# Three changes at once: message layers in packs, 16-bit token places, raw expert weights landing where their low parts go

**Trace summary.** How to read it: one execution, slowest core, us unless ns; L and a number is a source line. 1 busy time by engine, 2 the same in 40 slices (tenths; PEclk the granted TensorE clock), 3 DMA queues, 4 the chain that set the end, 5 groups by cost and what they waited for, 6 DMA issues and landing times.

```text
span 4191.8 us, 61860 instructions
## 1 busy us (share of the span) xinstructions
PE 3903.0 (93%) x19097; PEld 3097.8 (74%) x19098; DVE 2589.1 (62%) x3861; ACT 1784.3 (43%) x2835; POOL 615.5 (15%) x1116
## 2 busy tenths in 40 slices
PE   5899996879948999999999999999999999999999
PEld 4688884544427878787887888878888778777877
DVE  5377674235665765766557555776557466777673
ACT  4211111110014554655546444665446355666563
POOL 0000000000002222122112221222222112221221
PEclk8999998989969999999999999999999999999999
DMA  2001001012126875868668666887668578888884
GB/s 80 28 24 29 21 23 46 0 34 93 61 79 211 276 248 175 287 223 281 204 209 294 217 217 205 286 294 228 218 216 267 167 246 282 279 294 294 276 294 117
DMA packets 216775, 767.46 MB, mean 183 GB/s; under 512 B 23922, under 2 KB 27370, under 8 KB 216562
## 3 DMA queue, kind: packets, MB, share of 16 engines
q1 hardware_dynamic: 184158, 648.15, 43.0%
q0 software_dynamic: 32544, 118.38, 12.5%
HBM read 699.05 MB, written 67.39 MB: 183 GB/s over the span
## 4 chain that ended last, share of the span: by engine, by line
issue 41%; DMA 18%; POOL 6%; POOLq 5%
DMA out<-late,idx 18%; POOL late L1640 3%; POOLq L1639 2%; POOL meta L1632 2%; POOL meta L1634 1%; POOLq L1635 1%; POOLq L1631 1%; POOLq L1660 1%; POOLq L1629 1%; POOL meta L1628 0%; POOLq L1653 0%; POOLq L1658 0%; POOLq L1663 0%; POOLq L1656 0%; POOL wpart L1626 0%
## 5 line engine op out<-in xcount | busy, mean ns | idle before, releaser
L1402 PE MATMUL ps<-whi,xT 128*128 128x512 f32 x5136 | 1629.2, 392 | 2.1 <-DVE xT L1558 2.1
L1542 DVE TENSOR_TENSOR wlo<-late,whi 128x1024 fp32r<-128x1024 f32 x1152 | 1348.4, 1220 | 159.8 <-ACT whi L1466 157.4
L1466 ACT ACTIVATE whi<-late 128x1024 fp32r<-128x1024 f32 x1152 | 1152.2, 1059 | 376.3 <-DMA late<-in_weights 201.1
L1402 PEld LDWEIGHTS ps<-whi,xT 128*128 128x128 f32 x5136 | 965.5, 188 | 201.8 <-issue 2.5
L1402 PE MATMUL ps<-wlo,xT 128*128 128x512 f32 x2568 | 1000.5, 390 | 0.0
L1421 PE MATMUL ps<-whi,hxT 128*128 128x512 f32 x2568 | 689.9, 398 | 0.0
L1566 DVE TENSOR_TENSOR late<-ps,late 128x256 f32<-128x256 f32 x321 | 134.9, 422 | 699.6 <-ACT late L1480 652.7
L1402 PEld LDWEIGHTS ps<-wlo,xT 128*128 128x128 f32 x2568 | 483.3, 188 | 97.2
L1421 PEld LDWEIGHTS ps<-whi,hxT 128*128 128x128 f32 x2568 | 466.4, 188 | 86.7
L1480 ACT ACTIVATE late<-ps 128x256 f32<-128x256 f32 x321 | 122.5, 382 | 597.6 <-PE ps L1402 590.9
L1421 PE MATMUL ps<-wlo,hxT 128*128 128x512 f32 x1284 | 345.3, 391 | 0.0
(11 more groups left out here) (252 smaller groups left out, 3940.2 us busy)
## 6 DMA issues: line engine op xcount, KB each, us to landing
late<-in_weights SPq DMA_DIRECT2D x1152, 512.0 KB, 5.5
arena<-in_wqkv SPq DMA_DIRECT2D x48, 256.0 KB, 2.7
arena<-in_x POOLq DMA_DIRECT2D x10, 500.0 KB, 9.3
out<-arena SPq DMA_DIRECT2D x10, 500.0 KB
xn<-arena SPq DMA_DIRECT2D x10, 500.0 KB
arena<-in_wout SPq DMA_DIRECT2D x1, 4096.0 KB, 21.0
late<-in_rows SPq DMA_DIRECT2D x1, 2800.0 KB
arena<-in_x SPq DMA_DIRECT2D x6, 448.0 KB
```

Of the source, the lines that this page charges most:

```text
L1402: mm = nc.tensor.matmul(m.ps[:, i, :], m.xT[a][:, c, :], m.third[i][b][:, c, :], start=(c == 0 and (a, b) == PARTS[0]), stop=(c == DC - 1 ...
L1466: nc.scalar.activation(piece(m.whi, q), m.raw[q % RAW], ACT.Copy).then_inc(hi_done, 1)
L1542: nc.vector.tensor_tensor(piece(m.wlo, q), m.raw[q % RAW], piece(m.whi, q).bitcast(F32), ALU.subtract).then_inc(lo_done, 1)
```

**Old kernel.**

| what | value |
|---|---|
| timed, median of 3 | 4192.21 us |
| profiled execution, its own time | 4193.64 us |
| span of the profile | 4191.8 us |
| granted TensorE clock, mean | 0.974 |
| PE / PE loads / DVE / ACT / POOL busy | 93 / 74 / 62 / 43 / 15 % |
| first to last gate-and-up matmul (experts) | 1269.4 to 4172 us |
| two thirds of gate and up of a block (48 matmuls), start to next transpose | 2005.85 to 2016.74 us: 10.9 us |
| silu of a third (ACT L1480), mean | 382 ns, 321 times |
| product with up (DVE L1566), mean | 422 ns, 321 times |
| low part of a piece (DVE L1542), mean | 1220 ns, 1152 times |
| one-hot of places (DVE L1548), mean | 1488 ns, 110 times |
| DMA rate, 1 us slices 2028 to 2045 us | 156 to 422 GB/s, 10 of the 17 over 360 |
| scale of the down result (ACT L1511), mean | 680 ns, 214 times |

**Task.**

```python
# graph network, the part that matters here
for i in range(N_LAYERS):                       # 3
    agg = segment_sum(h[src], dst, num_segments=n)
    z = h + agg                                 # the kernel: (adj + I) @ h, h is 1250 x 256
    z = relu(z @ layer_Wa[i] + layer_ba[i])
    z = z @ layer_Wb[i] + layer_bb[i]
    z = relu(layernorm(z, layer_ng[i], layer_nb[i]))
    h = h + z
...
# experts: 64 of them, each token goes to its best 8
scores = softmax(x @ gate_w.T)
topk_w, topk_ids = top_k(scores, 8); topk_w = topk_w / topk_w.sum(-1)
g = ragged_dot(sorted_tokens, w_gate.T, group_sizes)   # 1024 -> 768
u = ragged_dot(sorted_tokens, w_up.T, group_sizes)
out = ragged_dot(silu(g) * u, w_down.T, group_sizes)   # 768 -> 1024
y = sum over the 8 of out * topk_w
```

**Patch.** The loads of the message weights are issued ahead of the broadcast of the bias and scale rows, and TensorE waits for them only at the Wa product. Each message layer is done in packs of 3, 4 and 3 tiles instead of two halves; ScalarE copies the Wb results out of PSUM, and VectorE's normalisation takes fewer passes. The table of token places is int16 instead of float32. For the experts, pieces 0 to 5 still have the six raw buffers (one each, no ring); pieces 6 to 17 land in `wlo` itself, each where its low part will stand, so their loads wait until TensorE has read the old low part: pieces 6 and 7 for the second third of the last block of the expert, 8 to 11 for its third third, 12 to 17 for its down product. Pieces 0 to 5 of the expert after the next are issued in between.

```diff
--- before.py
+++ after.py
@@ -198,6 +198,8 @@
     m.den = m.ekey[:, :, :].rearrange("p a b -> p (a b)")[:, 0:418]
     m.h = sb("h", [P, T, DB])
     m.raw = [late[:, i * PIECE:(i + 1) * PIECE] for i in range(RAW)]
+    m.landing = m.raw + [nc.alloc_sbuf_tensor_at(f"landing{q}", [P, PIECE], F32, offset=arena_at + 4 * (WCOLS + q * PIECE))[:, :]
+                         for q in range(RAW, PIECES)]
     at = RAW * PIECE
     m.xg = late[:, at:at + D]
     m.ex = late[:, at + D:at + D + F]
@@ -236,7 +238,7 @@
     m.mprev = small(T + 1, E, dt=BF16)
 
     hs = m.h[:, :, :].rearrange("p t f -> p (t f)")
-    m.place = hs[:, 0:T * E].rearrange("p (t e) -> p t e", t=T)
+    m.place = hs[:, 0:T * E // 2].bitcast(I16).rearrange("p (t e) -> p t e", t=T)
     m.sel = hs[:, T * E:4 * T * E].bitcast(BF16).rearrange("p (t e k) -> p t e k", t=T, e=E)
     m.cnt = small(8, E)
     m.tabp = sb("tabp", [P, 2, 2], I32)
@@ -262,13 +264,13 @@
         xn2 = nc.dram_tensor("xn2", [N + PADROWS, D], F32, kind="Internal").ap()
         tabd = nc.dram_tensor("tabd", [2 * P, 2], I32, kind="Internal").ap()
         w = Names()
-        w.raw_in = [ctx.enter_context(nc.semaphore(f"raw_in{i}")) for i in range(RAW)]
+        w.raw_in = [ctx.enter_context(nc.semaphore(f"raw_in{i}")) for i in range(PIECES)]
         w.w1_in, w.w2_in, w.rows_in, w.cols_in, w.gatew_in, w.made = (
             ctx.enter_context(nc.semaphore(n)) for n in ("w1_in", "w2_in", "rows_in", "cols_in", "gatew_in", "made"))
         normalise(nc, m, w, x, cols, rows, w1, w2)
         encode(nc, m, w, srcT, dstT, dst)
-        attention(nc, m, w, wqkv, rows)
-        messages(nc, m, w, wa, wb)
+        attention(nc, m, w, wqkv)
+        messages(nc, m, w, wa, wb, rows)
         combine(nc, m, w, x, wd1, wd2, wout, gatew, xn2, out)
         route(nc, m, w, tabd, weights)
         experts(nc, m, w, weights, xn2, out)
@@ -570,7 +572,7 @@
                                         ALU.add).then_inc(h_kept, 1)
 
 
-def attention(nc, m, w, wqkv, rows):
+def attention(nc, m, w, wqkv):
 
 
     NS = len(SPANS)
@@ -875,12 +877,6 @@
         widened = ctx.enter_context(nc.semaphore("widened"))
         block = ctx.enter_context(nc.Block())
 
-        @block.sync
-        def _(sp):
-            for a, b in ((0, EVEN), (EVEN, TP)):
-                sp.dma_start(m.rows[a:b, DB:ROWLEN],
-                             rows[:, DB:ROWLEN].to_broadcast([b - a, ROWLEN - DB])).then_inc(w.rows_in, 16)
-
         @block.scalar
         def _(act):
             for s in range(HT):
@@ -900,8 +896,10 @@
                 nc.vector.tensor_tensor(d, d, m.ident[0:TP, 0:TP], ALU.add)
 
 
-def messages(nc, m, w, wa, wb):
+def messages(nc, m, w, wa, wb, rows):
     NS = len(SPANS)
+    PACKS = ((0, 3), (3, 7), (7, 10))
+    NP = len(PACKS)
     with ExitStack() as ctx:
         def sem(name):
             return ctx.enter_context(nc.semaphore(name))
@@ -915,27 +913,30 @@
         def _(sp):
             sp.dma_start(m.wab[:, 0:LAYERS * BC, :], wa.rearrange("l (c p) n -> p (l c) n", p=P)).then_inc(w_in, 16)
             sp.dma_start(m.wab[:, LAYERS * BC:, :], wb.rearrange("l (c p) n -> p (l c) n", p=P)).then_inc(w_in, 16)
+            for a, b in ((0, EVEN), (EVEN, TP)):
+                sp.dma_start(m.rows[a:b, DB:ROWLEN],
+                             rows[:, DB:ROWLEN].to_broadcast([b - a, ROWLEN - DB])).then_inc(w.rows_in, 16)
 
         @block.tensor
         def _(pe):
-            pe.wait_ge(w_in, 32)
             for i in range(LAYERS):
 
 
-                for g, half in ([(g, 0) for g in range(4)] + [(g, 1) for g in range(4)]
-                                + [(g, half) for g in range(4, G) for half in range(2)]):
+                for g, pack in ([(g, p) for p in range(NP) for g in range(4)]
+                                + [(g, p) for g in range(4, G) for p in range(NP)]):
                     f, s = groups[g]
                     at, n = SPANS[s]
                     k = 2 * G * i + g
-                    if k >= 4 and half == 0:
+                    if k >= 4 and pack == 0:
                         pe.wait_ge(kept, k - 3)
                     if i and g == 0:
-                        pe.wait_ge(h_ready, 2 * i - 1 + half)
-                    for c in range(half * HT, (half + 1) * HT):
+                        pe.wait_ge(h_ready, NP * (i - 1) + pack + 1)
+                    for c in range(*PACKS[pack]):
                         mm = nc.tensor.matmul(m.ps[:, k % 4, 0:n], m.h[0:TP, c, f * P:(f + 1) * P],
                                               m.adjT[0:TP, c, at:at + n], start=(c == 0), stop=(c == T - 1))
-                    if half:
+                    if pack == NP - 1:
                         mm.then_inc(mm_done, 1)
+                pe.wait_ge(w_in, 32)
                 for g, (f, s) in enumerate(groups):
                     at, n = SPANS[s]
                     k = 2 * G * i + G + g
@@ -957,6 +958,19 @@
         @block.scalar
         def _(act):
             for i in range(LAYERS):
+                def keep_zz(pack):
+                    for t in range(*PACKS[pack]):
+                        k = T * i + t
+                        act.wait_ge(zz_done, k + 1)
+                        if i:
+                            act.wait_ge(h_ready, NP * (i - 1) + pack + 1)
+                        nc.scalar.activation(m.zz[0:TP, t, :], m.ps[0:TP, 4 + k % 4, 0:DB], ACT.Copy).then_inc(zz_kept, 1)
+
+                def root(pack):
+                    v = slice(*PACKS[pack])
+                    act.wait_ge(var_ready, NP * i + pack + 1)
+                    nc.scalar.activation(m.rs[0:TP, v], m.ve[0:TP, v], ACT.Sqrt).then_inc(root_done, 1)
+
                 for g, (f, s) in enumerate(groups):
                     at, n = SPANS[s]
                     k = 2 * G * i + g
@@ -968,22 +982,22 @@
                     act.wait_ge(mm_done, k + 1)
                     nc.scalar.activation(m.aT[:, f, at:at + n], m.ps[:, k % 4, 0:n], ACT.Relu,
                                          bias=col(m, "ba", i * BC + f)).then_inc(kept, 1)
-                for half in range(2):
-                    v = slice(half * HT, (half + 1) * HT)
-                    act.wait_ge(var_ready, 2 * i + half + 1)
-                    nc.scalar.activation(m.rs[0:TP, v], m.ve[0:TP, v], ACT.Sqrt).then_inc(root_done, 1)
+                keep_zz(0)
+                keep_zz(1)
+                root(0)
+                keep_zz(2)
+                root(1)
+                root(2)
 
         @block.vector
         def _(dve):
             dve.wait_ge(w.rows_in, 48)
             for i in range(LAYERS):
-                for half in range(2):
-                    a, b = half * HT, (half + 1) * HT
-                    for t in range(a, b):
-                        k = T * i + t
-                        dve.wait_ge(zz_done, k + 1)
-                        nc.vector.tensor_tensor(m.zz[0:TP, t, :], m.ps[0:TP, 4 + k % 4, 0:DB], row(m, "bb", i, DB),
-                                                ALU.add).then_inc(zz_kept, 1)
+                for pack, (a, b) in enumerate(PACKS):
+                    z = m.zz[0:TP, a:b, :]
+                    dve.wait_ge(zz_kept, T * i + b)
+                    nc.vector.tensor_tensor(z, z, row(m, "bb", i, DB).unsqueeze(1).to_broadcast([TP, b - a, DB]),
+                                            ALU.add)
                     dve.drain()
                     for t in range(a, b):
                         nc.vector.bn_stats(m.zstats[0:TP, t, :], m.zz[0:TP, t, :])
@@ -991,16 +1005,15 @@
                     for t in range(a, b):
                         nc.vector.bn_aggr(m.mv[0:TP, 2, t, :], m.zstats[0:TP, t, :])
                     dve.drain()
-                    inverse_root(nc.vector, var_ready, root_done, 2 * i + half + 1, m.mv[0:TP, 2, a:b, 1],
+                    inverse_root(nc.vector, var_ready, root_done, NP * i + pack + 1, m.mv[0:TP, 2, a:b, 1],
                                  m.ve[0:TP, a:b], m.rs[0:TP, a:b], m.nt[0:TP, a:b])
                     for t in range(a, b):
-                        nc.vector.tensor_scalar(m.zz[0:TP, t, :], m.zz[0:TP, t, :], m.mv[0:TP, 2, t, 0:1],
-                                                m.rs[0:TP, t:t + 1], ALU.subtract, ALU.mult)
+                        nc.vector.scalar_tensor_tensor(m.zz[0:TP, t, :], m.zz[0:TP, t, :], m.mv[0:TP, 2, t, 0:1],
+                                                       row(m, "ng", i, DB), ALU.subtract, ALU.mult)
                     dve.drain()
-                    z = m.zz[0:TP, a:b, :]
-                    nc.vector.tensor_tensor(z, z, row(m, "ng", i, DB).unsqueeze(1).to_broadcast([TP, HT, DB]), ALU.mult)
-                    dve.drain()
-                    nc.vector.tensor_tensor(z, z, row(m, "nb", i, DB).unsqueeze(1).to_broadcast([TP, HT, DB]), ALU.add)
+                    for t in range(a, b):
+                        nc.vector.scalar_tensor_tensor(m.zz[0:TP, t, :], m.zz[0:TP, t, :], m.rs[0:TP, t:t + 1],
```

(48 more changed lines are left out.)

**Outcome.** The kernel now needs 10.1% more time.

The change made the kernel slower: 4609.85 us against 4192.21 us (medians of three runs each, 4607.98 to 4634.33 and 4191.2 to 4193.42), a ratio of 1.1014 with a 95% interval of 1.0958 to 1.1071. That is 417.6 us more.

What follows compares the result with a forecast made beforehand. The prediction took the experts, where TensorE all but never stops, to fill most of the span. Late loads there, plus 95 to 260 us, and message layers, minus 25, made plus 70 to 235: 4340 us, range 4245 to 4440.

Steps and rivals of the forecast that it cites:

- the wait at each change of expert: Experts: TensorE loses 2 to 3.6 us at each of 63 changes, 126 to 227 us, of which 61.8 were lost already.
- Message layers: Before the experts: minus 15 us as first matmuls no longer wait for weights, minus 10 from packs and fewer passes.
- Int16 places: Table of token places: shortens work that nothing waits for, worth 0 to 2 us.
- The landing of pieces 12 to 17: Experts: loads issued only after the down product; the sixth piece lands 9.5 to 10.8 us after it.
- The five steps: Experts: 1.25 to 1.5 us for each piece landing after the first, at some 350 to 420 GB/s.
- TensorE's waits: Experts: 126 to 227 us at a new block's first transpose, and 30 to 95 at the last third of h.
- The chain from the start of the next block's first matmul to the transpose: Experts: landing, rounding, scaling, silu, product and hand-overs take 13 to 14.5 us; TensorE asks after 10.9.
- The old wait: Experts before the change: 61.8 us in 51 pieces, all put at the transpose of a new block's first third.
- its strongest case for a faster kernel: Experts: loads land faster and early loads remove the old 61.8 us; about 4150 us; faster by over 0.2% given 0.06.

**Why the prediction was wrong.**

The prediction had the direction, and the late loads as the reason, and forecast 4340 us with a range of 4245 to 4440; the kernel took 4609.85. Two terms of its sum failed: the lower clock after a wait was left out, and the wait at each change of expert was too small.

**The main cause of the outcome.** Pieces 6 to 17 of the next expert's weights land in the place of the low parts that TensorE is still reading, so their loads start only when TensorE has finished with them; ScalarE and VectorE convert them in program order ahead of work that TensorE waits for, and TensorE stands still. With the old loads put back, and the rest of the change kept, the kernel took 4168.2 us: all of the loss, 442 us, is in the loads. With only pieces 12 to 17 held until the down product's end it took 4526.3, with only 6 to 11 held until TensorE's thirds 4410.8. With every load as in the change, and only the conversions moved behind the next block's silu and behind the last third of h, it took 4316.5: two thirds of the loss go with that order. Why the rest stays is open. Lack of DMA time is not the main cause: in the 28 experts of one block, which leave the DMA engines least time to spare (busy 0.99 in one of them before the change), the change cost 4.4 us each over the old loads (34.2 against 29.7 from scaling to scaling), and in the 35 others 8.8 us (66.6 against 57.8).

**Message layers, right.** The forecast was 15 us from the weights' place on the queue and 10 from the packs of tiles. The first matmul came 16.9 us earlier, the stage after the layers started 28.4 us earlier (903.04 against 931.43), and the experts 32.5 us earlier; with the old loads put back the whole kernel took 28 us less than the kernel before beside it. The forecast of 25 was a little small.

**Int16 places, right in size.** They were to bring 0 to 2 us by shorter work that nothing waits for. The one-hot operation, which reads them, did not get shorter (1492 ns where it took 1488), so nothing of the time is seen to come from them.

**The landing of pieces 12 to 17, a little short.** The sixth piece was to land 9.5 to 10.8 us after the down product, from 3.3 us for the first and 1.25 to 1.5 for each of the others. In the change of expert shown, ScalarE took it up 10.4 us after its group's issue; over all 63 it was 11.3 us on average (10.0 to 12.4). The five steps were right, 1.44 us each, but the first piece came after 4.1 us: the forecast had used the shortest landing of the rows it read. The rate behind the steps was 350 to 420 GB/s. The Trainium skill, page "DMA: Bandwidth & Descriptors", section "Where 436 GB/s comes from", gives about 358 GB/s as one core's half of what a stack of HBM delivers, and says that this binds transfers between HBM and SBUF. From 2105.0 to 2112.5 us after the change, with one core at work, the DMA engines moved 411 to 413 GB/s. The measurement decides: one core alone went beyond that share over these 7.5 us.

**TensorE's waits, undersized.** The prediction put the two kinds of wait at 156 to 322 us in all (126 to 227 at the first transpose, 30 to 95 at the last third of h). They are 272.5 and 82.9 us, 355 together, against 61.8 before. The second lies inside its range; the first is 45 us over the upper end, 4.3 us a change of expert instead of 2 to 3.6. The chain from the start of the next block's first matmul to the transpose was forecast at 13 to 14.5 us and took 15.5 on average. Of the 1.0 us over the upper end, 0.7 is the later landing; the rest arises in the 28 experts of one block, where ScalarE's first silu and VectorE's product started 0.4 and 0.3 us later than in the others. So the wait was 4.9 us into an expert of one block and 3.9 into the others. Whether the expert before had one block or more made no difference (4.4 and 4.3 us), so nothing shows a wait that carries over into the next. In the whole expert stage TensorE stood still for 293.7 us more; with the 32.5 us of the earlier start taken off, that alone gives 4453 us.

**The old wait, misread.** The prediction took all 61.8 us of the old wait for the transpose of a block's first third, and in its strongest case for a faster kernel, 4150 us, the early loads of pieces 0 to 5 removed it. Only a third of it stood there. The other two thirds (43 of the 64 us of the whole expert stage) stood at the transpose of the last third, in the experts of one block, as in the last of these rows of the kernel before, which are one block's three transposes:

```profile
1472.92 0.44 PE L1411 MATMUL ps<-ident,late 128*128 128x128 f32 x2 [1.75 <-DVE late L1566]
...
1478.69 0.38 PE L1411 MATMUL ps<-ident,late 128*128 128x128 f32 x2
...
1484.77 0.44 PE L1411 MATMUL ps<-ident,late 128*128 128x128 f32 x2 [1.75 <-DVE late L1566]
```

After the change the wait at the last third's transpose is gone, and the one at the first third's grew from 21 to 272.5 us, as ScalarE still converts 12 to 17 before the silu. Nor do the 4150 us of that case follow from its own terms: 25 us from the message layers and 61.8 us of the wait, off 4192, give 4105.

**The clock, left out.** This is the step that was missing altogether, and the larger error. The sum priced TensorE's waits at their length and the matmuls behind them at their old duration. After a wait of 1.90 us at 2112.6 us, four matmuls took 1.97 us instead of 1.11, with a granted clock of 0.53 from 2112.5 to 2116.0, the 1.2 GHz level; over the expert stage the granted clock fell from 1.00 to 0.95 and the same 14124 matmuls were busy 153 us longer. That is a third of the stage's loss of 447 us: without it the time would have been 4453 us, 13 us over the range. Filling part of each wait with 14 useless matmuls raised the clock to 0.98 and made the kernel 43 us faster, 4566.8 us, though it did 896 matmuls more. The Trainium skill, page "TensorE: Matmul & The Clock Gate", section "HAM oscillation — how this bites in real kernels", describes waits for DMA between bursts of matmuls that bring the clock down again and again; by that rule a periodic wait costs more than its length, and this trace agrees.

**What to carry to other kernels.**

Landing raw data in the place of its converted result saves memory, but it moves the load from the time when the converter is done with a buffer to the time when the last reader is done with the old result; ask which engine's release now starts the load, and what stands behind the conversion in each program. If such loads must be late, put the work that the busiest engine waits for ahead of the conversion: here that alone gave back 293 of 442 us. Look then at what stands in front of the next such piece of work: with the six conversions moved behind the first silu, the second silu came late in experts of one block, and TensorE waited 143 us there. And price a periodic wait of TensorE at more than its length: here 294 us of extra standing still came with 153 us of slower matmuls.

**What the runs showed of the hardware that was not expected.**

The length of one wait does not tell whether the clock falls. The stretches of the kernel after around two waits, the first of 1.90 us (2110.7 to 2112.6), the second of 3.56 us (2128.1 to 2131.6):

```profile
2110.00:2112.50 2.50, 0.69 (x4) 0.22 (x2) 1.22 (x1) 2.27 (x4) 0.00 (x0) 1.00 1.02 413
2112.50:2116.00 3.50, 3.41 (x8) 2.71 (x9) 3.43 (x4) 2.10 (x3) 0.00 (x0) 0.53 1.03 408
...
2127.50:2131.50 4.00, 0.56 (x3) 0.14 (x1) 2.99 (x5) 2.97 (x6) 0.43 (x2) 1.00 0.00 0
2131.50:2137.00 5.50, 5.38 (x25) 4.46 (x26) 0.82 (x3) 0.38 (x1) 1.35 (x1) 1.00 0.62 95
```

The shorter wait was followed by a granted clock of 0.53, the longer one by 1.00. After a third wait, of 3.60 us at 2042.0, matmuls ran at half speed for 6 us (one each 0.43 us up to 2047.9, then one each 0.23). What sets this was not tried. The mean over the stage does not follow the idle time closely either: it was 0.95 with 367 us of standing still, 0.94 with 309 us (only the down product's pieces held, matmuls busy for 2977 us instead of 3002), and 1.00 with 73 us (old loads).

Two causes that were each large alone, 243 and 358 us, cost 442 together. Removing one and reading off the difference (199 us for the down product's pieces, 84 for the others) would have made both look smaller than they are.
